# Transformer layer on one core: x in four transfers, first projections in five banks, first splits and first queries rearranged

**Trace summary.** How to read it: one execution, slowest core, us unless ns; L and a number is a source line. 1 busy time by engine, 2 the same in 40 slices (tenths; PEclk the granted TensorE clock), 3 DMA queues, 4 the chain that set the end, 5 groups by cost and what they waited for, 6 DMA issues and landing times. The chain is left out here.

```text
span 1157.0 us, 15636 instructions
## 1 busy us (share of the span) xinstructions
PE 951.9 (82%) x4821; PEld 606.5 (52%) x4821; DVE 553.7 (48%) x1400; ACT 430.8 (37%) x990; POOL 515.7 (45%) x681
## 2 busy tenths in 40 slices
PE   2466888887669996989999993899995399999996
PEld 1223344343346774767777771566664156666664
DVE  5344455555347774932222223899983422222221
ACT  2114455554415543855555551222230222222221
POOL 0414354442325553003984434566630346666663
PEclk9859899998879997969999997999997599999999
DMA  5326233331100002214444444433312622222221
GB/s 164 99 79 209 62 86 85 82 85 34 42 1 19 20 20 92 78 32 133 139 139 137 139 131 153 134 118 95 98 51 100 239 37 44 45 42 44 46 44 13
DMA packets 60783, 98.62 MB, mean 85 GB/s; under 512 B 12960, under 2 KB 49632, under 8 KB 60064
## 3 DMA queue, kind: packets, MB, share of 16 engines
q1 hardware_dynamic: 44960, 69.00, 19.1%
q0 software_dynamic: 15600, 28.23, 10.8%
q10 hardware_dynamic: 144, 0.39, 0.1%
HBM read 68.09 MB, written 30.21 MB: 85 GB/s over the span
## 5 line engine op out<-in xcount | busy, mean ns | idle before, releaser
L1914 DVE COPY el_hT<-el_h 128x128 f32<-128x128 f32 (+1 forms) x134 | 54.7, 408 | 300.4 <-PE el_h L1862 300.4
L1740 POOL DMA_INDIRECT el_xg<-rows_l,FROM x118 | 113.9, 965 | 147.0 <-PE el_x L1844 123.6
L1831 PE MATMUL el_gu<-gate_up_sb_l,el_xT 128*128 x312 | 142.0, 598 | 1.8 <-ACT el_xT L1886 1.8
L579 ACT ACTIVATE sa_pT<-sa_ps_unit 128x512 f32<-128x512 f32 (+1 forms) x176 | 92.2, 559 | 106.8 <-PE sa_ps_unit L462 106.3
L1880 ACT ACTIVATE el_sil<-el_gu 128x128 f32<-128x128 f32 (+1 forms) x134 | 49.6, 370 | 219.4 <-PE el_gu L1831 219.4
L1831 PE MATMUL el_gu<-shared_weights,el_xT 128*128 x380 | 109.7, 412 | 3.3 <-ACT el_xT L1886 1.5
L330 POOL TENSOR_SCALAR_AFFINE_SELECT sa_pT<-sa_pT 128x256 f32<-128x256 f32 (+1 forms) x96 | 45.5, 482 | 131.7 <-ACT sa_pT L579 131.7
L637 DVE CUSTOM_DVE_ANT_0 sa_masked<-sa_ps_s,sa_mask 128x384 bf16<-128x384 f32 (+1 forms) x128 | 75.1, 620 | 40.5 <-PE sa_ps_s L447 40.4
L462 PE MATMUL sa_ps_unit<-sa_stack 99*128 99x512 bf16 (+3 forms) x256 | 65.3, 312 | 34.8 <-DMA sa_stack<-sa_mrow 34.4
L1831 PEld LDWEIGHTS el_gu<-gate_up_sb_l,el_xT 128*128 128x128 f32 x312 | 56.8, 192 | 59.5 <-issue 59.5
L1831 PEld LDWEIGHTS el_gu<-shared_weights,el_xT 128*128 128x128 f32 x380 | 66.0, 193 | 40.8 <-issue 35.5
(11 more groups left out here) (237 smaller groups left out, 1854.9 us busy)
## 6 DMA issues: line engine op xcount, KB each, us to landing
sorted_y_l<-el_yg SPq DMA_DIRECT2D x95, 128.0 KB
split_keys<-sa_parts SPq DMA_DIRECT2D x16, 384.0 KB, 2.5
sa_stack<-split_keys SPq DMA_DIRECT2D x32, 192.0 KB
shared_weights<-gate_up_l SPq DMA_DIRECT2D x1, 4352.0 KB, 13.3
sa_stack<-split_keys SPq DMA_DIRECT2D x32, 128.0 KB
rows_l<-x_xn SPq DMA_DIRECT2D x32, 128.0 KB, 1.7
shared_weights<-down_l SPq DMA_DIRECT2D x8, 512.0 KB, 4.1
down_sb_l<-down_l SPq DMA_DIRECT2D x1, 2176.0 KB, 8.2
```

What stands on the lines that cost most here:

```text
L579: nc.scalar.activation(pT[j][:, lo:hi, :], unit[n % 3][:, :(hi - lo) * w].rearrange("p (h t) -> p h t", h=hi - lo), ACT.Exp).then_inc(s_ex, 1)
L1740: nc.gpsimd.indirect_dma_start(xg[:, t % R, :], None, g.rows[m.name], bass.IndirectOffsetOnAxis(ap=g.FROM[:, t - first:t - first + 1], axi ...
L1831: last = nc.tensor.matmul(gu_ps[r % 2][:, n:n + w], xT[:, r % 2, c, :], gate_up[:, e_mid, c, n:n + w], start=c == 0, stop=c == CC - 1)
L1914: nc.vector.tensor_copy(hT[:, r % 2, :, :].rearrange("p c n -> p (c n)"), h_ps[:, :I]).then_inc(s_he, 1)
```

**Old kernel.**

| | before |
|---|---|
| median of three runs | 1152.71 us |
| profiled execution: its own time | 1158.83 us |
| profiled execution: span of the trace | 1157.0 us |
| mean granted TensorE clock | 0.915 of full |
| TensorE busy (matmuls) | 951.9 us, 82% |
| VectorE busy | 553.7 us, 48% |
| ScalarE busy | 430.8 us, 37% |
| GpSimd busy | 515.7 us, 45% |
| DMA over the span | 98.62 MB, 85 GB/s |

**Task.**

```python
x = x + L0_xattn(layernorm(x), ctx_512)      # causal self-attention (16 heads of 16) plus cross-attention
x = x + L0_ffn(layernorm(x))                 # 16 experts, 4 of them per token, and a shared one
x = x + L1_xattn(layernorm(x), ctx_512)      # cross-attention, 16 heads of 64
x = x + L1_ffn(layernorm(x))                 # 8 experts, 2 of them per token
# the part that matters here (x: 4 x 512 x 256, float32):
q, k, v = heads(xn @ Wq + bq), heads(xn @ Wk + bk), heads(xn @ Wv + bv)
att = where(causal, q @ k.T / sqrt(16), -inf)
y = softmax(att) @ v
```

**Modification.** x comes in four transfers with a semaphore each, and the statistics of a batch start when its transfer is in. The weights of q and k are loaded by ScalarE's queue and reordered by ScalarE in the first stage, into a buffer of the layer. The first five projections go to five PSUM banks. The splits of the first two turns are done by VectorE, and the rows of minus ones are set by GpSimd. SyncE stacks the queries of group 0 before it stores the keys, and groups 1 to 3 after both stores of turn 1.

```diff
 def norm_stats_dve(nc, dve, g, b):
-    with dve.Fori(0, NT // 4) as i:
-        for k in range(4):
-            nc.vector.bn_stats(b.st6[:, bass.ds(4 * i + k, 1), :].squeeze(1), g.X[:, bass.ds(4 * i + k, 1), :].squeeze(1))\
-                .then_inc(b.s_stats, 1)
+    for t in range(NT):
+        if t % TPB == 0:
+            dve.wait_ge(b.s_x[t // TPB], 16)
+        nc.vector.bn_stats(b.st6[:, t, :], g.X[:, t, :]).then_inc(b.s_stats, 1)
...
             def _(sp):
-                sp.dma_start(g.X[:, :, :], g.inputs["x"].rearrange("(t p) c -> p t c", p=P)).then_inc(s_x, 16)
-                loads = [(g.w0[:, i, :, :], g.inputs["attn0"][i].rearrange("(c p) n -> p c n", p=P)) for i in range(5)]
+                for k in range(B):
+                    sp.dma_start(g.X[:, k * TPB:(k + 1) * TPB, :], g.inputs["x"][k * T:(k + 1) * T, :].rearrange("(t p) c -> p t c", p=P))\
+                        .then_inc(b.s_x[k], 16)
+                loads = [(g.w0[:, i, :, :], g.inputs["attn0"][i].rearrange("(c p) n -> p c n", p=P)) for i in range(2, 5)]
...
             def _(act):
                 act.dma_start(g.consts[:, :], g.inputs["consts_d"]).then_inc(s_const, 16)
+                for a in range(2):
+                    act.dma_start(g.w0[:, a, :, :], g.inputs["attn0"][a].rearrange("(c p) n -> p c n", p=P)).then_inc(s_wqk, 16)
+                act.wait_ge(s_wqk, 32)
+                for a in range(2):
+                    for m in range(CC):
+                        nc.scalar.activation(g.wqk[:, a, m, :].rearrange("p (c d h) -> p c d h", c=CC, d=D0),
+                                             g.w0[:, a, m, :].rearrange("p (c h d) -> p c d h", c=CC, d=D0), ACT.Copy)
                 act.wait_ge(g.s_eps, 1)
                 norm_stats_act(nc, act, g, b)
...
+        first_banks = {(0, QUERY): pa, (0, KEY): s_ps[0], (0, None): s_ps[1], (1, QUERY): s_ps[2], (1, KEY): unit[0]}
+
+        def split(eng, engine, n, a, step):
+            if step == 0:
+                eng.wait_ge(s_full[a], n + 1)
+                engine.tensor_tensor(rest[:, a, :], full[:, a, :], parts[:, a, 0, :], ALU.subtract).then_inc(s_step[a], 1)
+            if step == 1:
+                engine.tensor_tensor(parts[:, a, 1, :], full[:, a, :], parts[:, a, 0, :], ALU.subtract).then_inc(s_step[a], 1)
+            if step == 2:
+                eng.wait_ge(s_step[a], n * 2 + 2)
+                engine.tensor_tensor(parts[:, a, 2, :], rest[:, a, :], parts[:, a, 1, :], ALU.subtract).then_inc(s_parts[a], 1)
...
             def _(pool):
-                for n in range(2):
-                    for a in range(2):
-                        for step in range(3):
-                            split(n, a, step)
+                pool.wait_ge(s_init, 4)
+                for k in range(4):
+                    if k > 0:
+                        pool.wait_ge(s_minus, k)
+                    nc.gpsimd.memset(stack[KEYS:KEYS + MAX, k, KEY, :, :], -1.0).then_inc(s_minus, 1)
+                pool.wait_ge(s_minus, 4)
                 split_max(0)
...
-                for n in range(2):
-                    for a in range(2):
-                        keep(n, a)
-                    for k in range(KG):
-                        fill(n * KG + k)
+                for a in range(2):
+                    keep(0, a)
+                    fill(0, (a,))
+                keep(1, QUERY)
+                keep(1, KEY)
+                for group in range(1, 4):
+                    fill(group)
                 max_rows(0)
...
-                project(0, QUERY, (s_wqk, CC))
-                pe.wait_ge(s_wqk, 2 * CC)
-                project(0, KEY, (s_full[QUERY], 1))
-                project_values(0, (s_full[KEY], 1))
-                project(1, QUERY, (s_ve, 1))
-                project(1, KEY, (s_full[QUERY], 2))
+                project(0, QUERY, (s_bias, 16))
+                project(0, KEY, (s_bias, 16), bank=first_banks[0, KEY])
+                project_values(0, (s_bias, 16), bank=first_banks[0, None])
+                project(1, QUERY, (s_bias, 16), bank=first_banks[1, QUERY])
+                project(1, KEY, (s_bias, 16), bank=first_banks[1, KEY])
+                pe.wait_ge(s_ve, 1)
+                pe.wait_ge(s_full[QUERY], 2)
+                pe.wait_ge(s_full[KEY], 2)
                 for u in range(NB):
                     scores(0, u)
...
             def _(dve):
                 for a in range(2):
-                    for m in range(CC):
-                        nc.vector.tensor_copy(wqk[:, a, m, :].rearrange("p (c d h) -> p c d h", c=CC, d=D0),
-                                              g.w0[:, a, m, :].rearrange("p (c h d) -> p c d h", c=CC, d=D0)).then_inc(s_wqk, 1)
+                    for step in range(3):
+                        split(dve, nc.vector, 0, a, step)
                 dve.wait_ge(s_init, 4)
                 place_values(0)
-                for k in range(4):
-                    nc.vector.memset(stack[KEYS:KEYS + MAX, k, KEY, :, :], -1.0).then_inc(s_minus, 1)
+                for a in range(2):
+                    for step in range(3):
+                        split(dve, nc.vector, 1, a, step)
                 for u in range(NB):
                     maxima(0, u)
```

More of the change, by code:

```diff
@@ L155, in tiles @@
                     step(4 * i + k, k)
-        s_x = st.enter_context(nc.semaphore("ld_x"))
+        b.s_x = [st.enter_context(nc.semaphore(f"ld_x{k}")) for k in range(B)]
+        s_wqk = st.enter_context(nc.semaphore("ld_wqk"))
         s_const = st.enter_context(nc.semaphore("ld_const"))
@@ L192, in _ @@
             def _(dve):
-                dve.wait_ge(s_x, 16)
                 norm_stats_dve(nc, dve, g, b)
@@ L253, in sem @@
             return st.enter_context(nc.semaphore("sa_" + name))
-        wqk = sb("wqk", [P, 2, CC, C])
         full = sb("full", [P, 2, T])
@@ L273, in stage_self_attention @@
         pa = ps("pa", [P, T])
-        s_wqk, s_init, s_minus, s_bias, s_bq = sem("wqk"), sem("init"), sem("minus_ones"), sem("bias"), sem("bq")
+        s_init, s_minus, s_bias, s_bq = sem("init"), sem("minus_ones"), sem("bias"), sem("bq")
         s_proj, s_full = [sem("q"), sem("k")], [sem("q_out"), sem("k_out")]
@@ L300, in _ @@
                 nc.gpsimd.tensor_copy(mask[:, T - P:], const(g, "causal")).then_inc(s_init, 1)
[L302 to L312, removed]
                 def split_max(group):
@@ L331, in causal @@
                                             channel_multiplier=-1).then_inc(s_sel, 1)
-                for n in range(2):
-                    for a in range(2):
-                        for step in range(3):
-                            split(n, a, step)
+                pool.wait_ge(s_init, 4)
[4 more added lines that the diff above has]
+                pool.wait_ge(s_minus, 4)
                 split_max(0)
                 for step in range(3):
-                    split(2, QUERY, step)
+                    split(pool, nc.gpsimd, 2, QUERY, step)
                 for group in range(GROUPS):
@@ L346, in _ @@
                     if what:
-                        split(*what, 0)
+                        split(pool, nc.gpsimd, *what, 0)
                     causal(group, 1, 0, 2)
@@ L350, in _ @@
                     if what:
-                        split(*what, 1)
+                        split(pool, nc.gpsimd, *what, 1)
                     causal(group, 2, 0, 4)
@@ L354, in _ @@
                     if what:
-                        split(*what, 2)
+                        split(pool, nc.gpsimd, *what, 2)
             @block.sync
@@ L365, in keep, with fill @@
                     sp.dma_start(dram(n, a).rearrange("(j p) t -> p j t", j=3), parts[:, a, :, :]).then_inc(s_dram[a], 16)
-                def fill(group):
+                def fill(group, sides=(QUERY, KEY)):
                     n, k = group // KG, group % 4
-                    for a in range(2):
+                    for a in sides:
                         sp.wait_ge(s_dram[a], n * 16 + 16)
@@ L409, in _, with project @@
             def _(pe):
-                def project(n, a, free, chunks=range(CC)):
+                def project(n, a, free, chunks=range(CC), bank=pa):
                     if chunks[0] == 0:
@@ L414, in project @@
                     for m in chunks:
-                        last = nc.tensor.matmul(pa[:, :], wqk[:, a, m, c * P:(c + 1) * P], g.XT[:, m, b * T:(b + 1) * T],
+                        last = nc.tensor.matmul(bank[:, :], g.wqk[:, a, m, c * P:(c + 1) * P], g.XT[:, m, b * T:(b + 1) * T],
                                                 start=m == 0, stop=m == CC - 1)
@@ L418, in project, with project_values @@
                         last.then_inc(s_proj[a], 1)
-                def project_values(n, free):
+                def project_values(n, free, bank=pa):
                     pe.wait_ge(*free)
@@ L425, in project_values @@
                             first = b * T + kt * P
```

(11 more changed lines are left out.)

**Outcome.** The edit saved 0.9% of the run time.

| | before | changed |
|---|---|---|
| median | 1155.79 us (7 runs, 1150.26 to 1161.55) | 1145.65 us (7 runs, 1143.12 to 1149.08) |
| ratio | | 0.991, 95% interval 0.9888 to 0.9932 |
| profiled execution: its own time | 1158.83 us | 1145.65 us |
| profiled execution: span | 1157.0 us | 1143.8 us |
| mean granted TensorE clock | 0.915 | 0.923 |

The change makes the kernel 0.9% faster: 10.4 us of the median of before, with an interval from 7.9 to 12.9. (With seven runs the median of before is 1155.79 us; of the first three it was 1152.71.) The busy times hardly move, as they should: what went is waiting at the start.

The account below looks back on a forecast made before the run. The first 82 us were taken as bound by a serial chain with no engine full, ending with the maxima's row. The sum was 1152.7 - 3.3 - 5.9 = 1143.5 us, if later groups simply shift; range 1134 to 1152.

Parts of the forecast that it names:

- Both terms of the sum: Start of the kernel, first 82 us: -3.3 us for the first stage and -5.9 us for the second.
- The first stage was put at -3.3 us: Load of x and statistics: about 4 us less by four transfers, minus about 0.7 for competing weights.
- the other term: Second stage, -5.9 us; it includes about 0.6 us for the weight copies leaving the start.
- Three quarters of the statistics: First stage: three quarters of the sixteen bn_stats (5.33 us) hide behind the load of x, about 4 us less.
- The 0.7 us put down for weights that compete with x: First stage: loss of about 0.7 us because the weights of q and k now compete with x.
- The self-attention's start was put at -5.9 us: Second stage: scores start about 6 us sooner, and the maxima's row lands 6 us sooner, not 10.
- the reorder's 0.6: Second stage: weight copies (3.18 us) leave the start, but PE waits for the bias transfer; about 0.6 us won.
- The first key parts were to be ready 3.6 us sooner: Second stage: free banks and VectorE's splits bring the first key parts from 40.93 us to about 37.3.
- nothing ahead of the keys of group 0: Second stage: queries stacked while keys are made, nothing else ahead of the keys; scores (56.18) start about 6 us sooner.
- That the row would stay behind the reloads, at 9 us a group,: SyncE's queue: groups 1 to 3 start reloading at about 49 and end at 76, the maxima's row behind them.
- The strongest way to the other side: Start: eighteen reloads ahead of the maxima's row eat the second term, weights delay x and the square root; 1153 us.
- second term: Second stage, from the weight copies to the landing of the maxima's row: -5.9 us.

**Why the prediction was right, and which of its terms were off.**

**Main cause.** The time fell by 0.9% because the kernel's first 82 us are a serial chain without a full engine, and the change shortens it at both ends. With the first stage of the change alone (x in four transfers, weights loaded and reordered by ScalarE) the kernel took 0.9947 of before (0.9924 to 0.9971); with everything but that, 0.9963 (0.9943 to 0.9984); the product is 0.991, which the whole change measured twice. In the traces the chain's last link, the first score matmul that uses the row of maxima, came at 82.11 us before, at 78.58 with the first stage put back, and at 75.89 and 74.87 in two traces of the whole change.

**The total.** 1143.5 us was forecast, 9.2 us or 0.8% less; measured was 0.9% less (a median of 1145.65 against 1155.79). The direction, the place and the size held, but the size in part by luck. Both terms of the sum act ahead of that first score matmul with the row (from here on, "at the row"), so the sum wanted it 9.2 us sooner, near 73 us; it came 6.2 and 7.2 us sooner. The time gained some 3 us more than that (10.4 us, interval 7.9 to 12.9), and where is open. Part of it can lie in the one trace of before: there the clock rose during the first projection, which took 3.39 us and the second 1.96, where the two traces of the changed kernel have 3.78 us and then 2.82 and 2.99.

**The first stage was put at -3.3 us.** The weights' reorder leaving the start was counted in the other term, at 0.6; with it the forecast for this part is 3.9. At the first projection it was 3.15 us (29.15 to 26.00), so the mechanism is right and the size a little over: the statistics run behind the load and end 2.83 us sooner, and the square root still waits for its table (1.28 us, now at 14.22 and not at 17.06). Three quarters of the statistics were to hide behind the load; with the first stage alone, eight of the sixteen still ran after 10.45 us, so about half hid. The 0.7 us put down for weights that compete with x is shown apart by no run. In time the stage alone gave 6.1 us, interval 3.4 to 8.8, which holds 3.9; no trace shows where the rest would be. Part goes with the clock: the nine runs had a mean clock of 0.9198, the 23 of before beside them 0.9175, which at the 0.7 us for each 0.001 fitted to those 23 runs is an estimated 1.6 us.

**The self-attention's start was put at -5.9 us; this is the step that was over-sized.** Without the reorder's 0.6 it is 5.3 us. Everything but the first stage gave 3.5 us at the row (82.11 to 78.58) and 4.3 us in time (1.9 to 6.6, an interval that still holds 5.3). The reloads of groups 1 to 3 were to start at about 49 us; in that run they started at 52.71. Two links failed:

- The first key parts were to be ready 3.6 us sooner, of which 3.0 from banks and splits. They were 1.7 sooner (40.93 to 39.26). The splits did what their durations say, but TensorE ran the first two projections at the lower of its two levels, 1.2 GHz, for longer: the granted clock was 0.50 from 29 to 33 us and 0.65 from 33 to 36, and they took 3.78 and 2.98 us, where before they took 3.39 and 1.96. Where the clock rose sooner, in the trace with all changed but SyncE's order (3.40 and 2.21 us), the key parts were ready 6.1 us sooner (34.84) behind a first projection that started 3.1 us sooner, so the forecast 3.0 came out. The Trainium skill, "TensorE: Matmul & The Clock Gate", in "What's actually happening", says that how many matmuls of a kernel run at the lower clock varies from run to run. The traces agree: the first projection took 1.98 us in one of these executions, 3.23 to 3.40 in three, and 3.78 in four.
- The forecast had nothing ahead of the keys of group 0. But the reloads of the queries are ahead of the keys' store on the same queue, and the store needed 7.95 us to land, where the median of all such stores is 2.5. With SyncE's order of before (both stores of a turn, then its reloads) both were in at 37.83 us. The late store also holds up ScalarE, which wrote the key parts of turn 1 only from 45.87 us on, and with them the stores and reloads behind. Hence the new order was worth only 1.7 us at the row (77.58 to 75.89), and in time its gain could not be told from none (0.991 against 0.9938 with intervals of a quarter per cent each way).

The Trainium skill, "DMA: Bandwidth & Descriptors", in "Queues, rings and completion order", says that each DMA engine takes the descriptors of a queue in order and that a completion count lands only after that engine's earlier writes. By that rule the small row must wait for the reloads before it on the engines that it shares with them. This agrees with the run that moved it: issued at the same moment but ahead of group 3's reload, the row was used 4.0 us sooner (71.85 us against 75.89; 3.0 against the second trace of the change).

**That the row would stay behind the reloads, at 9 us a group,** was right: the three groups took 8.7 us each in the whole change (49.71 to 75.89) and 8.6 with the first stage put back. That their forecast times, 49 and 76 us, came true as well is luck. The sum took the first stage's 3.3 us off on top of them, but with the first stage put back the same reloads ran from 52.71 to 78.58, so it took the first stage to bring them to 49 and 76. The old order and the new one both leave the row to land about 10 us after its issue (11.2 and 9.6). Taking one group from ahead of it gave a ratio of 0.9841 to the kernel before (four runs, 0.9793 to 0.9889), the lowest of all the kernels run. The wait for the row is not one of the start alone: in the whole self-attention TensorE's matmuls wait for such rows seven times before, 34.4 us in all, and eight times in each trace of the changed kernel, 26.8 and 28.7 us.

**The strongest way to the other side**, the eighteen reloads eating the whole second term and x delayed by the weights, did not occur: the second term lost 1.8 of its 5.3 us at the row, and the square root came 2.84 us sooner.

**A single trace misled twice.** The first trace of the changed kernel is 13.2 us ahead at the end and 6.2 at the row; the second is 8.5 and 7.2. The trace with the first stage alone has it 0.7 us ahead at the row, the runs have it 6.1 us ahead in time. Its profiled execution was the slowest of nine, at a granted clock of 0.913, the lowest of them. With the first stage put back, the trace's lead of 3.5 us at the row is 0.6 us at the first matmul behind the self-attention.

**Still open**: the 3 us that the time gained and the row did not, and the split of the second term between splits and order. With the splits back on GpSimd the ratio was 0.9944, with the old order 0.9938, the whole change 0.991; each alone is worth about 0.3%, and the intervals are nearly as wide.

**What to carry to other kernels.**

In a start that no engine fills, find the transfer that lands last and count what stands ahead of it on its queue: a 12 KB row that the next matmul waits for belongs ahead of the 768 KB of a later group. Moving it made its use 4.0 us sooner, more than the 3.15 us that the whole first stage gave at the first projection. Sending the first half of the data early helps only if it does not delay the store that the second half waits for; price an early transfer by what it puts in front of the next one. Where a change is worth a few microseconds in a kernel whose times spread over 10, read its size at the place where it acts and in more than one trace, and check that the parts, each run alone and left out, multiply to the whole.

**What the runs showed of the hardware.**

- Queries and keys reload the same number of bytes (384 KB a group), but not at the same speed. The queries' reloads of group 0, with the keys' store behind them, ran at 44 GB/s with a share of 0.12 of the DMA engines from 42 to 45.8 us; the keys' reloads, issued at 45.80, let the scores start at 49.79, at a share of 0.66 and 197 GB/s (which includes a store issued at 47.09). Two of the three transfers of the queries read a part several times over, with the number of copies (3 or 2) as the outer dimension of the pattern that reads DRAM; the keys' have 48, 32 or 16 rows there. The Trainium skill, "DMA: Bandwidth & Descriptors", in "Why a DMA increments its semaphore by 16 and not by 1", says that a transfer is spread over the largest number of engines, up to 16, that divides the outer dimension of both sides, which would be 3 and 2 here; the share of 0.12, or 1.9 engines, fits that. A kernel with another pattern for the queries was not run, so that this is the cause is argued, not shown.
- The spread of the whole kernel's time goes with the granted clock. The nine runs with the first stage alone went from 1148.98 us at a mean clock of 0.924 to 1160.88 us at 0.913; the ten with the old order from 1144.63 at 0.925 to 1154.49 at 0.915. Between those extremes that is about 1 us for each 0.001, as much as the change under study; a line fitted to the 23 runs of the kernel before gives 0.7.
- In the changed kernel ScalarE's copy at the start has a table load of its own ahead of it (1.28 us at 2.27, hidden behind the load of x), and the square root has another, of 1.28 us at 14.22, which is not hidden.
